# Two sets of PSUM banks in turn for the last pairs, and the first quad's projections moved to steps two and three, in a fused cross-attention and mixture-of-experts kernel

## The edit

- Steps: the projections of the first quad, which stood one each in steps 2, 3, 4 and 5, stand as one in step 2 and three in step 3. Each of the four has a bank of its own (`ps_s[:, 0..3]`), so TensorE doesn't wait for `lo_done` of the one before. From job 4 on all is as before.
- SyncE: the writes of jobs 1, 2 and 3 are all issued ahead of the reads of 1 and 2; then x of batch 8, then the reads of 3. x of batch 3 and `wq` are loaded ahead of `wv`.
- ScalarE: a one-column copy at the very start.
- Last pairs: from pair 48 on the odd ones use `ps_s[:, 0..2]` instead of b5, b6, b7, and the three waits that guard these banks look two pairs back instead of one.

The diff, cut (VectorE and ScalarE take `projections_at(i)`, `ps_proj(job)`, `pe_gsh(t)`, `pe_xn3(i)` and `pe_sh(d)` in the same way):

```diff
+    TAIL0 = SPLIT // 2 - HELD + 2
...
+    def projections_at(i):
+
+        if i.number < 6:
+            return [Batch(0, n, BATCHES, 8) for n in {2: (0,), 3: (1, 2, 3)}.get(i.number, ())]
+        return [i.before(2)] if i.before(2).exists() else []
...
+        spare_act = sb("spare_act", [P, 1])
...
-        ps_proj = b4[:, :]
+        def ps_proj(job):
+            return ps_s[:, job.slot4, :] if job.number < 4 else b4[:, :]
...
-        pe_sh = b5[:, :]
-        pe_gsh = b6[:, :]
-        pe_xn3 = b7[:, :].rearrange("p (c t) -> p c t", c=DC)
+        def paired(q, bank, second):
+
+            return second if q.number >= TAIL0 and q.number % 2 else bank[:, :]
+
+        def pe_sh(q):
+            return paired(q, b5, ps_s[:, 0, :])
+
+        def pe_gsh(q):
+            return paired(q, b6, ps_s[:, 1, :])
+
+        def pe_xn3(q):
+            return paired(q, b7, ps_s[:, 2, :]).rearrange("p (c t) -> p c t", c=DC)
+
+        def room_of(q):
+
+            return q.before(1) if q.number <= TAIL0 else q.before(2)
...
+            def load_x_when_free(n):
+                after(sp, S["x_res_done"], n.before(8))
+                after(sp, S["xn_done"], n.before(8))
+                load_x(n)
...
-            for b in (1, 2):
+            for b in (1, 2, 3):
                 load_x(Batch(0, b, BATCHES))
             sp.dma_start(qk_bias[:, 0:2], wk_b).then_inc(wk_in, 16)
-            sp.dma_start(wv_sb[:], chunked(wv_t)).then_inc(wv_in, 16)
             sp.dma_start(wq_sb[:], chunked(wq_t)).then_inc(wq_in, 16)
             sp.dma_start(qk_bias[:, 2:4], wq_b).then_inc(wq_in, 16)
+            sp.dma_start(wv_sb[:], chunked(wv_t)).then_inc(wv_in, 16)
...
-            def keep_halves(job):
+            def write_halves(job):
 
                 kind, q = job.slot4, quad_of(job)
-                room, stacked, group = halves_dram[q.slot, kind], (k_t, q_t)[kind // 2][q.slot], 64 * (kind % 2)
+                room = halves_dram[q.slot, kind]
                 after(sp, S["lo_done"], job)
-                writes = ((0, qk_hi), (1, qk_lo), (2, qk_hi))[:3 if kind < 2 else 2]
-                for block, half in writes:
+                for block, half in ((0, qk_hi), (1, qk_lo), (2, qk_hi))[:3 if kind < 2 else 2]:
                     if kind == 0 and block == 2:
                         after(sp, S["shifted_made"], job.before(5), 4)
                     sp.dma_start(room[block], half[kind][:]).then_inc(halves_out[kind], 16)
-                after(sp, halves_out[kind], q, 16 * len(writes))
+
+            def read_halves(job):
+
+                kind, q = job.slot4, quad_of(job)
+                room, stacked, group = halves_dram[q.slot, kind], (k_t, q_t)[kind // 2][q.slot], 64 * (kind % 2)
+                after(sp, halves_out[kind], q, 48 if kind < 2 else 32)
                 for n, block in enumerate((0, 1) if kind < 2 else (0, 0)):
                     sp.dma_start(stacked[group + 32 * n:group + 32 * n + 32],
...
-                if n.exists():
-                    after(sp, S["x_res_done"], n.before(8))
-                    after(sp, S["xn_done"], n.before(8))
-                    load_x(n)
+                if n.exists() and n.number not in (3, 8):
+                    load_x_when_free(n)
...
-                if job.exists():
-                    keep_halves(job)
+                if i.number == 4:
+                    first_jobs = [Batch(0, k, BATCHES, 8) for k in range(4)]
+                    for k in (1, 2, 3):
+                        write_halves(first_jobs[k])
+                    for k in (1, 2):
+                        read_halves(first_jobs[k])
+                    load_x_when_free(Batch(0, 8, BATCHES, 8))
+                    read_halves(first_jobs[3])
+                elif job.exists() and job.number in (0, *range(4, BATCHES)):
+                    write_halves(job)
+                    read_halves(job)
...
+            act.wait_ge(consts, 1)
+            copy(spare_act[:], minus_half[:])
             act.wait_ge(setup_v, 1)
...
-                if job.exists():
+                for job in projections_at(i):
                     kind = job.slot4
-                    if isinstance(job.number, int) and job.number == 0:
+                    if job.number == 0:
                         act.wait_ge(wk_in, 32)
-                    if isinstance(job.number, int) and job.number == 2:
+                    if job.number == 2:
                         act.wait_ge(wq_in, 32)
...
                                  ).then_inc(S["hi_done"], 1)
                 if b.exists():
...
-                    a.activation(tsh[t.slot][:], pe_gsh[:, 0:2 * P], ACT.Tanh, scale=0.5
+                    a.activation(tsh[t.slot][:], pe_gsh(t)[:, 0:2 * P], ACT.Tanh, scale=0.5
...
+                    copy(xn3_t[i.slot], pe_xn3(i)).then_inc(S["xn3_kept"], 1)
 
...
-                if job.exists():
+                for job in projections_at(i):
                     kind = job.slot4
                     after(dve, S["hi_done"], job)
                     after(dve, halves_out[kind], quad_of(job).before(1), 48 if kind < 2 else 32)
-                    v.scalar_tensor_tensor(qk_lo[kind][:], ps_proj, qk_bias[:, kind:kind + 1], qk_hi[kind][:],
...
                                            ALU.add, ALU.mult).then_inc(S["gsh_done"], 1)
...
-                    v.tensor_tensor(total[d.slot].rearrange("p j d -> p (j d)"), pe_sh,
+                    v.tensor_tensor(total[d.slot].rearrange("p j d -> p (j d)"), pe_sh(d),
...
+                    if s.number == 0:
+                        pe.wait_ge(S["lo_done"], 4)
                     if s.slot4 == 0:
                         for kind in range(4):
                             landed(pe, qk_in[kind], quad_of(s), 32)
...
-                if job.exists():
+                for job in projections_at(i):
                     kind, q = job.slot4, quad_of(job)
                     weights, source = ((wk_sb, c_t), (wq_sb, xn_t))[kind // 2]
-                    if isinstance(job.number, int) and job.number == 0:
+                    if job.number == 0:
                         pe.wait_ge(wk_in, 32)
-                    if isinstance(job.number, int) and job.number == 2:
+                    if job.number == 2:
                         pe.wait_ge(wq_in, 32)
...
                         after(pe, S["xnt_kept"], job.before(-1))
-                    after(pe, S["lo_done"], job.before(1))
+                    if job.number > 4:
+                        after(pe, S["lo_done"], job.before(1))
                     for c in range(DC):
-                        m = mm(ps_proj, weights[:, c, (kind % 2) * P:(kind % 2 + 1) * P], source[q.slot][:, c, :],
...
@@ -1386,24 +1431,24 @@
                     pe.wait_ge(S["tables_kept"], 2 * PARTS)
                 if t.exists():
                     after(pe, S["xn3_kept"], t)
-                    after(pe, S["hsh_done"], t.before(1))
+                    after(pe, S["hsh_done"], room_of(t))
                     for n in range(2):
                         for c in range(DC):
-                            m = mm(pe_gsh[:, n * 2 * P:(n + 1) * 2 * P], gu_sb[:, c, n * I:(n + 1) * I],
+                            m = mm(pe_gsh(t)[:, n * 2 * P:(n + 1) * 2 * P], gu_sb[:, c, n * I:(n + 1) * I],
                                    xn3_t[t.slot][:, c, :], c == 0, c == DC - 1)
                     m.then_inc(S["gsh_made"], 1)
                 if i.exists():
                     after(pe, S["xn3_done"], i)
-                    after(pe, S["xn3_kept"], i.before(1))
+                    after(pe, S["xn3_kept"], room_of(i))
                     for c in range(DC):
                         for j in range(2):
-                            m = t_(pe_xn3[:, c, j * P:(j + 1) * P], xn3[i.slot][:, j, c * P:(c + 1) * P], ident[:])
+                            m = t_(pe_xn3(i)[:, c, j * P:(j + 1) * P], xn3[i.slot][:, j, c * P:(c + 1) * P], ident[:])
                     m.then_inc(S["xn3_turned"], 1)
                 if d.exists():
                     after(pe, S["hsh_done"], d)
-                    after(pe, S["total_done"], d.before(1))
+                    after(pe, S["total_done"], room_of(d))
                     for j in range(2):
-                        m = mm(pe_sh[:, j * D:(j + 1) * D], hsh_t[d.slot][:, j * P:(j + 1) * P], sd_sb[:])
+                        m = mm(pe_sh(d)[:, j * D:(j + 1) * D], hsh_t[d.slot][:, j * P:(j + 1) * P], sd_sb[:])
                     m.then_inc(S["shared_made"], 1)
 
             for_attention(step, tile_step)
```

More of the change, by code:

```diff
@@ L639, in copy @@
                 return a.activation(dst, src, ACT.Copy)
+            act.wait_ge(consts, 1)
+            copy(spare_act[:], minus_half[:])
             act.wait_ge(setup_v, 1)
             def step(i):
-                job, b, s, o = i.before(2), i.before(3), i.before(LEAD), i.before(LEAD + 1)
+                b, s, o = i.before(3), i.before(LEAD), i.before(LEAD + 1)
                 w, p = i.before(LEAD + 2), i.before(LEAD + 3)
@@ L693, in step @@
```

(17 more changed lines are left out.)

## The program it belongs to

```
x, ctx: (128, 128, 256) fp32;  16 heads of 16;  16 experts of width 128, top 2
h  = layernorm(x)
q, k, v = h @ wq.T + wq_b, ctx @ wk.T + wk_b, ctx @ wv.T + wv_b
x1 = x + softmax(q k.T / sqrt(16)) v @ wo.T + wo_b          # per batch of 128 tokens
n  = layernorm(x1)
g  = sigmoid(n @ gate_w + gate_b); two largest, divided by their sum
y  = sum over the two of g_e * (silu(n @ wg_e) * (n @ wu_e)) @ wd_e
s  = (silu(n @ shared_wg) * (n @ shared_wu)) @ shared_wd
out = n + s + y        # float32; the scores' q and k are split into two fp16 halves
```

## Where the time went without the edit

| | before |
|---|---|
| median of 3 runs | 1804.75 us (1803.3 to 1805.06) |
| the profiled execution's own time | 1802.19 us |
| its span in the trace | 1800.4 us |
| TensorE busy | 1723.6 us, 96% |
| VectorE busy | 1515.5 us, 84% |
| ScalarE busy | 1089.5 us, 61% |
| GpSimd busy | 895.4 us, 50% |
| mean DMA | 196 GB/s |

### One profiled run, no edit

How to read it: one execution, slowest core, us unless ns; L and a number is a source line. 1 busy time by engine, 2 the same in 40 slices (tenths; PEclk the granted TensorE clock), 3 DMA queues, 4 the chain that set the end, 5 groups by cost and what they waited for, 6 DMA issues and landing times.

```text
span 1800.4 us, 60533 instructions
## 1 busy us (share of the span) xinstructions
PE 1723.6 (96%) x18460; PEld 1326.7 (74%) x18460; DVE 1515.5 (84%) x6256; ACT 1089.5 (61%) x2657; POOL 895.4 (50%) x1608
## 2 busy tenths in 40 slices
PE   5899999999999999999999997999999999999977
PEld 3566666666666666666666666889999989999865
DVE  5699999899989999999999887787777778888876
ACT  2466665656565666666665654555555577777775
POOL 3256555555555555556555555656666543222300
PEclk9899999999999999999999999999999999999999
DMA  6766677777777777676667643555555578888876
GB/s 188 178 185 183 189 195 210 202 198 213 196 201 201 200 198 213 186 203 184 181 183 187 168 122 104 165 157 165 166 168 164 168 218 267 265 269 263 263 256 199
DMA packets 237541, 352.08 MB, mean 196 GB/s; under 512 B 32035, under 2 KB 187044, under 8 KB 229028
## 3 DMA queue, kind: packets, MB, share of 16 engines
q1 hardware_dynamic: 211108, 276.61, 55.3%
q0 software_dynamic: 26112, 71.60, 12.3%
HBM read 196.79 MB, written 151.29 MB: 193 GB/s over the span
## 4 chain that ended last, share of the span: by engine, by line
PE 85%; DVE 7%; issue 3%; DMA 1%; DVEq 1%; ACT 1%; SPq 1%; POOL 0%; ACTq 0%; POOLq 0%
PE b L1185 50%; PE ps_s L1185 21%; PE b L1263 3%; PE ps_s L1369 3%; PE b L1227 2%; PE b L1400 2%; DVE neg_max L825 1%; PE b L1249 1%; PE b L1254 1%; PE ps_s L1258 1%; DVEq L371 1%; DVE k_room L1130 1%; DVE xn_t L1123 1%; DMA halves<-qk_lo 1%; DVE v_room L1079 1%
## 5 line engine op out<-in xcount | busy, mean ns | idle before, releaser
L623 POOL DMA_INDIRECT expert_out<-probs,dest x288 | 282.0, 979 | 307.0 <-ACT probs L639 168.5
L547 POOL TENSOR_TENSOR mv<-ve,minus_half 128x1 f32<-128x1 f32 x256 | 142.7, 557 | 371.2 <-DVE ve L795 371.1
L1185 PE MATMUL ps_s<-xn_t,probs 128*128 128x128 f32 x2304 | 305.3, 276 | 4.3 <-DVE v_room L1079 4.3
L825 DVE TENSOR_REDUCE neg_max<-ps_s 128x8 f32<-128x1024 f32 x256 | 300.1, 1214 | 10.5 <-PE ps_s L1185 10.5
L561 POOL DMA_INDIRECT expert_in<-xn,slot_int x256 | 261.3, 1021 | 71.7 <-issue 71.7
L651 ACT ACTIVATE probs<-ps_s 128x1024 f32<-128x1024 f32 x256 | 248.2, 1021 | 70.9 <-PE ps_s L1185 70.9
L1185 PEld LDWEIGHTS ps_s<-xn_t,probs 128*128 128x128 f32 x2304 | 280.8, 192 | 4.6 <-issue 4.5
L1185 PE MATMUL b<-v_room,k_room 128*128 128x256 f32 x576 | 176.8, 389 | 6.1 <-DVE k_room L1130 2.4
L1076 DVE COPY probs<-eg_sb 128x512 f32 x288 | 126.0, 437 | 44.9 <-PE ps_s L1185 31.5
L720 ACT ACTIVATE xn_t<-ps_s 128x128 f32<-128x128 f32 x288 | 79.8, 277 | 133.4 <-PE ps_s L1185 133.4
L639 ACT ACTIVATE probs<-b 128x256 f32<-128x256 f32 x288 | 110.3, 383 | 78.4 <-PE b L1185 75.1
(11 more groups left out here) (159 smaller groups left out, 3868.5 us busy)
## 6 DMA issues: line engine op xcount, KB each, us to landing
x_all<-expert_in SPq DMA_DIRECT2D x288, 129.0 KB, 2.2
k_room<-halves SPq DMA_DIRECT2D x128, 256.0 KB, 4.1
q_room<-halves SPq DMA_DIRECT2D x128, 256.0 KB, 3.9
q_room<-expert_out SPq DMA_DIRECT2D x64, 512.0 KB, 4.9
halves<-qk_hi SPq DMA_DIRECT2D x192, 128.0 KB, 2.1
x_all<-in_x SPq DMA_DIRECT2D x128, 128.0 KB, 3.5
c_t<-in_ctx_t SPq DMA_DIRECT2D x32, 512.0 KB, 5.0
halves<-qk_lo SPq DMA_DIRECT2D x128, 128.0 KB, 2.1
```

What stands on the lines that cost most here:

```text
L547: g.tensor_tensor(target[b.slot][:, 2:3], source[b.slot][:], minus_half[:], ALU.pow).then_inc(done, 1)
L623: g.indirect_dma_start(ys_dram[:, :], bass.IndirectOffsetOnAxis(ap=dest[four_of(d).slot4][:, d.slot4:d.slot4 + 1], axis=0), ye[d.slot8], N ...
L825: v.tensor_reduce(neg_max[s.slot][:, pair:pair + 2, :], ps_s[:, pair:pair + 2, :].rearrange("p r (c t) -> p r c t", c=HC), axis=AX.X, op=A ...
L1185: return t.matmul(dst, left, right, start=first, stop=last, skip_group_check=shared)
```

## Forecast, written ahead of the run

It took an engine loop to bound the last pairs and waits for halves the start, with TensorE full between. 1804.75 - 13 - 6.5 = 1785 us, 8 times in 10 between 1779 and 1792.

## Measured

The kernel now needs 1.1% less time.

| | before | changed |
|---|---|---|
| median | 1804.6 us (1803.3 to 1805.06) | 1783.76 us (1782.87 to 1784.72) |
| ratio, 95% interval | 1 | 0.9889 [0.9876, 0.9901] |
| the profiled execution's own time | 1802.19 us | 1782.87 us |
| its span in the trace | 1800.4 us | 1781.1 us |
| TensorE busy | 1723.6 us, 96% | 1721.1 us, 97% |

The account below looks back on a forecast made before the run.

Parts of the forecast that it names:

- 13 us in the last pairs: Pairs 49 to 63: a second set of banks removes the wait, so 15 turns of 0.86 us save 13 us.
- 6.5 us at the start: First and second quads: earlier projections and halves bring the scores forward, taken as 6.5 us saved.
- a loop between engines: Last pairs: gate and up matmuls come 4.11 us apart, each after idling for VectorE's product that frees their bank.
- the new bound, 3.25 us a turn: Last pairs with two bank sets: TensorE's own 3.3 us binds next; 3.25 us a turn was taken.
- The rival that the DMA engines would hold the turn at 4.11 us: Last pairs: DMA engines are the true limit, pairs keep 4.11 us; with its other half, some 1806 us; no separate chance.
- The rival's other half: Start: the second quad's halves, queued behind zero fills, come no earlier; with unchanged last pairs some 1806 us; no separate chance.
- it was said to begin at 18: Start: job 3's projection, at 24.08 us before, follows job 0 and two more of 1.9 us, at about 18.
- the landing of its halves near 30 us: Start: job 3's reads, issued at 35.17 us before, could go near 26 and land near 30.
- TensorE's own work until 32.5 us: Start: TensorE's other work up to step 7, ending at about 32.5 us, binds the first scores, 7 us earlier.
- The second quad's wait: Second quad's scores, at 77.91 us after waiting 4.95: hang on SyncE's queue, which moves up 6 to 9 us.

## Review

### Why the prediction was right, and which of its terms were off

The prediction was 1785 us as the sum of two savings, 13 us in the last pairs and 6.5 us at the start; measured were 1783.76 us, against 1804.6 before (ratio 0.9889, interval 0.9876 to 0.9901). Both savings were there, but that the total came out within 1.3 us is partly luck, since the two terms were off in opposite ways: the traces give 14.9 and about 4.5 us. Of these the 14.9 is firm, fifteen equal turns; the 4.5 is not, as kernels with the same code at the start differ by up to 2.2 us at that point. The two parts run alone measured 15.2 us (12.4 to 17.9) and 5.2 us (3.2 to 7.0), intervals wide enough to hold 13 and 6.5 as well; that the terms were off is shown by the traces, not by these times.

**The main cause: the last pairs no longer wait for the one PSUM bank of the gate and up matmuls.** The prediction named a loop between engines there, in which the next gate and up matmuls wait for the product on VectorE that frees their bank, 4.11 us a turn. That was right. In full the loop is: gate and up matmuls into b6, tanh on ScalarE, a product on VectorE, other VectorE work, the second product, and only then the next gate and up matmuls, with TensorE idle for 0.84 us. VectorE in the kernel before, around such a wait:

```profile
1739.79 0.42 DVE L1153 SCALAR_TENSOR_TENSOR v_room<-v_room,b 128x256 f32<-128x256 f32 x1 [1.18 <-ACT v_room L744]
1740.13 0.87 DVE L1159 SCALAR_TENSOR_TENSOR k_room<-q_room,kept,k_room 128x256 f32<-128x256 f32 x2
1740.92 0.41 DVE L1165 SCALAR_TENSOR_TENSOR v_room<-v_room,b 128x256 f32<-128x256 f32 x1
```

The work between the two products (1740.13 to 1740.92) is nearly as long as the wait. Putting the second product ahead of it would be another way to shorten the loop; it was not run.

With the bank taken in turn the fifteen last turns take 3.12 us. With the last pairs' part alone the kernel took 0.9916 of the time (interval 0.9901 to 0.9931), 15.2 us less; with the start's part alone 0.9971 (0.9961 to 0.9982), 5.2 us less. The change gives three banks a second one, and it is the one for the gate and up matmuls that counts: with only that one doubled, beside the changed start, the ratio is 0.9892 (0.9877 to 0.9908). The other two would have been free in time: in the changed kernel the sum that reads the down matmuls' bank ends 0.8 us ahead of the next pair's down matmuls (1747.96 and 1748.75 us), and the copy that reads the transposes' bank ends 1.9 us ahead of the next transposes (1746.43 and 1748.31).

**The size of that term: 13 us predicted, 14.9 measured.** The step that was off was the new bound, 3.25 us a turn. It came from TensorE's busy time in the window, 62.1 us in 19 turns, 3.27 us each. But this busy time holds the end of each group of matmuls that the next group overlaps when nothing stands between them. In the kernel before, the gate and up group counted 1.97 us, and the transposes behind it began 1.80 us after its start and the down group 0.44 us after that; the down group counted 1.03 us, and in the changed kernel the next group begins 0.87 us after its start. From start to start it is 1.80 + 0.44 + 0.87 = 3.11 us, and that is what the turn became (3.12). The Trainium skill says the same in "TensorE: Matmul & The Clock Gate", under "Step-by-step: what each phase is for": the drain of one matmul overlaps the fill of the next, so that only one that stands alone shows it. This case's trace agrees in the starts: the down group is recorded with 1.03 us in both kernels, but where nothing holds the next group back it begins 0.87 us after the down group's start. The recorded ends of matmuls are modelled by the profile, so it is the starts that count.

**The rival that the DMA engines would hold the turn at 4.11 us** did not come true. They were at 0.74 in the last pairs before and are at 0.98 with 325 GB/s now, and TensorE is busy in 38.00 of 38.00 us beside them. Reading two experts' rows of a pair took a median of 3.8 us to land and now takes 5.2; there are buffers for four pairs, and TensorE did not wait. So the DMA engines are not the bound at 3.12 us; how much faster a turn they would allow no run shows. The rival's other half, that the second quad's halves come no earlier behind the zero fills, did not come true either: its scores began 4.3 us earlier.

**The start: 6.5 us predicted, about 4.5 by the trace.** The projections moved about as predicted (jobs 2 and 3 take 17.16 to 20.76 us, so that job 3 begins near 19; it was said to begin at 18). What failed is the step that put the landing of its halves near 30 us, so that TensorE's own work until 32.5 us would bind. TensorE's own work before the scores ended at 33.4 us, 0.9 us later than said, and then it waited 1.64 us more for the halves. The reads went out at 27.48, not near 26, and took 6.9 us to land instead of some 4, as the chain of waits of the changed kernel has it:

```profile
27.48 0.43 SPq L447
27.91 0.04 issue
27.95 6.94 DMA q_room<-halves
34.89 0.14 issue
35.03 0.41 PE ps_s L1227 x8
```

Four jobs' halves, three x tiles, the next context and the zero fills come within a few us of each other, and the DMA engines are at a share of 1.00 from 20 to 40 us (0.76 in the kernel before), so the first scores begin at 35.03 us. That the crowding is what lengthened the reads is argued from these numbers and not shown; no run took the crowding away while leaving the rest as it was. Two small parts of the change at the start were not run apart either. ScalarE's one-column copy moved its table load of 1.28 us from 7.68 to 0.72 us, and the loads were reordered; the first key projection still began at 11.40 us, where it had begun at 11.11, so no gain of theirs is seen there.

**The second quad's wait stayed** (5.47 us, 4.95 before), where the prediction let it move with SyncE's queue by 6 to 9 us; it moved by 4.3. Its cause is the place of the zero fills, SyncE's writes of zeros into the buffer of the experts' inputs: four of them, 1.9 us of issue, stood in each of four steps ahead of the halves' writes. With the fills issued between the writes and the reads, while SyncE waits for the writes to land, the second quad's scores began at 69.61 us without a wait instead of at 73.61. The kernel then took 0.9869 of the time before (0.9854 to 0.9884), which overlaps the changed kernel's 0.9876 to 0.9901, so the gain in time is not clear of the noise. With all fills moved to step 2 this wait went as well, but the first scores came at 41.91 us and the ratio was 0.9889 as without the move. There the DMA engines were full from 10 to 20 us (share 1.12 as the view counts it, 0.34 in the changed kernel), an x tile was loaded over 7 us later, and the first projection's halves were read back 6.5 us later though their writes had been issued only 0.9 us later: both the issue time and the traffic of the fills have to stand where nobody waits for them.

**The gain at the start needs the new order of the DMAs**, not the earlier projections alone: with the three projections together, but each job's halves written and read back before the next, job 3's reads went out at 34.20 us, the first scores came at 38.79, and the ratio was 0.9921, no better than with the last pairs' part alone. The new order with the projections left in their old steps was not run. In the kernel before job 3's projection began at 24.08 us, so its writes could not have gone out before 24 us as they do in the changed kernel; that the earlier projections are needed too is argued from this. In the run with the halves taken job by job 3.4 us passed from the issue of job 2's last write (25.85 us) to its reads (29.29), for 128 KB a write, and SyncE sat through such a wait for each of the jobs 1, 2 and 3. For DMAs that GpSimd issues, the Trainium skill states in "DMA: Bandwidth & Descriptors", under "Anatomy of one DMA — SWDGE (gpsimd) path", that about 2.0 us of each are fixed, most of it the receipt of the write, whatever its size. These writes are SyncE's, so the figure is not theirs; that a write which is waited for costs more than its issue is what the 3.4 us show here.

### What to carry to other kernels

Where an engine waits in each turn for the last reader of a PSUM bank, find the one bank whose wait closes the loop, and double that one (here it gave as much as doubling all three); take the new bound from start to start of groups with no idle time between them, not from busy time. Where writes must land before reads are issued on the same queue, issue all writes first, and put other DMAs that nobody waits for, fills for instance, between them and the wait. After moving work earlier, look at the DMA share of the stretch it moves into.

### What the runs showed of the hardware that was not expected

The same share of DMA time moves very different amounts: at 1.00 from 20 to 40 us 251 GB/s, at 0.98 in the last pairs 325 GB/s. A share near 1 did not mean that TensorE waits.

With a shorter wait at the start the clock fell all the same, only later. The first 16 score matmuls, behind 1.64 us of waiting instead of 5.57, ran at a granted clock of 1.00 (2.4 GHz) and took 0.62 us; in the kernel before they ran at 0.50 (1.2 GHz) and took 1.04 us. Then TensorE waited 2.28 us for VectorE's maxima. From 36 to 38 us it was busy for 0.02 us and the granted clock was 0.53, and the second group of 16, behind 0.37 us more for ScalarE, ran at 0.50 and took 1.04 us:

```profile
35.03 0.62 PE L1227 MATMUL ps_s<-k_room,q_room 64*128 64x128 f16 x16 [1.64 <-DMA q_room<-halves]
...
38.29 0.29 PE L1302 MATMUL ps_s<-ident_bf,max_parts 128*128 128x128 bf16 x1 [2.28 <-DVE max_parts L881]
38.95 1.04 PE L1227 MATMUL ps_s<-q_room,k_room 64*128 64x128 f16 x16 [0.37 <-ACT max_t L679]
```

Where the second quad's wait was gone (fills between writes and reads), the clock was 1.00 from 56 to 78 us; in the changed kernel, which waits 5.47 us there, it was 0.84 in the same stretch. How much of that order's gain is the clock was not measured apart.
